# GpSimd's low parts of weight blocks wait for the layernorm that uses its last reciprocal root

### What does this kernel compute?

```python
for i in range(4):
    h = _ln(x, ln1_g[i], ln1_b[i])
    q, k, v = split(h @ w_qkv[i])                        # 16 heads of 64
    x = _mha(q, k, v) @ w_sa_o[i] + b_sa_o[i] + x
    h = _ln(x, ln2_g[i], ln2_b[i])
    q = h @ w_q[i]; k, v = split(ctx @ w_kv[i])          # ctx: 375 x 192
    x = _mha(q, k, v) @ w_ca_o[i] + b_ca_o[i] + x
    h = _ln(x, ln3_g[i], ln3_b[i])
    x = gelu(h @ w_ff1[i] + b_ff1[i]) @ w_ff2[i] + b_ff2[i] + x
tok = ctx @ W_proj + b_proj
routed = softmax(x @ tok.T / 16) @ tok
ps_n, in_n = _ln(x, ...), _ln(routed, ...)
u, r = sigmoid([ps_n, in_n] @ W_u + b_u), sigmoid([ps_n, in_n] @ W_r + b_r)
cand = tanh([r * ps_n, in_n] @ W_n + b_n)
out = _ln((1 - u) * x + u * cand, g_out, beta_out)
```

### What was edited?

GpSimd remembers which norm operation of VectorE uses the root that it took last, and waits for it before each low part.

```diff
+            norm_due = 0
             for job in POOL_ORDER:
                 kind = job[0]
                 if kind == "wl":
 
                     n = W_AT[job[1:]]
                     pool.wait_ge(w_high[stage_of(n)], stage_use(n))
+                    if norm_due:
+                        pool.wait_ge(ln_xn, norm_due)
                     for c0 in range(0, BLK, PIECE):
...
                 elif kind == "pow":
                     power(job[2], ln_var, DVE_NTH[("stat",) + job[1:]], ln_rstd)
+                    norm_due = DVE_NTH[("norm",) + job[1:]]
```

### Where does the old version spend its time?

One profiled execution on the slowest core, in us unless ns is written; L12 is line 12 of the kernel. 1 busy time (PEld: TensorE's weight loads), 2 busy tenths in 40 slices (PEclk: granted clock), 3 DMA queues, 4 the chain that ended last, 5 costly groups with the idle time before them and its releaser, 6 DMA issues.

```text
span 556.6 us, 12528 instructions; the slowest of 8 cores (549.0 to 556.6 us)
## 1 busy us (share of the span) xinstructions
PE 509.9 (92%) x4260; PEld 439.4 (79%) x4260; DVE 406.3 (73%) x791; ACT 336.3 (60%) x880; POOL 143.9 (26%) x201
## 2 busy tenths in 40 slices
PE   0499999999999989999999999997999999999874
PEld 0397978788988877889887987786987878889763
DVE  2578768786858769885667788877558678894865
ACT  2439668885458548775449477682358467774311
POOL 3003030124032513224214315225332230235200
PEclk9999999999999989999999999999999999999878
DMA  6622553232332233411622223312232121240200
GB/s 179 224 77 77 156 166 116 77 105 78 125 131 78 77 113 86 134 39 39 208 78 77 105 78 116 112 39 68 81 138 78 39 77 39 77 134 2 67 0 17
DMA packets 14989, 51.59 MB, mean 93 GB/s; under 512 B 1792, under 2 KB 2016, under 8 KB 14928
## 3 DMA queue, kind: packets, MB, share of 16 engines
q1 hardware_dynamic: 14928, 50.80, 28.6%
HBM read 50.57 MB, written 0.23 MB: 91 GB/s over the span
## 4 chain that ended last, share of the span: by engine, by line
PE 71%; DVE 10%; issue 6%; ACT 6%; DMA 5%; POOL 1%; SPq 0%; DVEq 0%; POOLq 0%; ACTq 0%
PE ps L555 9%; PE ps L722 8%; PE ps L541 8%; PE ps L542 7%; PE ps L543 7%; PE ps L746 6%; PE ps L582 5%; PE ps L588 5%; PE ps L583 5%; DMA stage<-weights 3%; ACT probs L850 3%; DMA values<-ctx_t 2%; PE ps L570 2%; PE ps L569 2%; PE ps L668 2%
## 5 line engine op out<-in xcount | busy, mean ns | idle before, releaser
L518 POOL TENSOR_TENSOR w_low<-stage,w_high 128x256 fp32r<-128x256 f32 x136 | 102.3, 783 | 251.7 <-ACT w_high L841 251.7
L850 ACT ACTIVATE probs<-ps,minus_max 112x112 f32<-112x112 f32 (+1 forms) x258 | 116.5, 500 | 35.9 <-DVE minus_max L1076 29.4
L841 ACT ACTIVATE w_high<-stage 128x1024 fp32r<-128x1024 f32 x78 | 82.6, 1072 | 25.9 <-DMA stage<-weights 12.0
L1076 DVE TENSOR_REDUCE minus_max<-ps 112x2 f32<-112x750 f32 x64 | 58.3, 933 | 13.4 <-PE ps L722 12.5
L555 PEld LDWEIGHTS ps<-ident,probs 112*125 112x125 f32 (+1 forms) x518 | 59.7, 175 | 10.5 <-issue 8.9
L582 PE MATMUL ps<-hT_high,w_high 128*128 128x224 f32 x256 | 65.3, 280 | 2.2 <-ACT values L841 1.4
L555 PE MATMUL ps<-ident,probs 112*125 112x112 f32 (+1 forms) x518 | 64.7, 271 | 2.0 <-DVE probs L1087 0.8
L583 PE MATMUL ps<-hT_high,w_low 128*128 128x224 f32 x256 | 64.6, 277 | 0.0
L850 ACT ACTIVATION_READ_ACCUMULATOR probs<-ps,minus_max 112x1 f32 x258 | 61.6, 242 | 0.0
L1014 DVE TENSOR_TENSOR w_low<-stage,w_high 128x1024 fp32r<-128x1024 f32 x44 | 54.0, 1234 | 9.2 <-ACT w_high L841 9.2
L508 POOL TENSOR_TENSOR rstd<-var_eps,minus_half 112x1 f32<-112x1 f32 x30 | 18.6, 620 | 143.7 <-DVE var_eps L986 143.6
(11 more groups left out here) (137 smaller groups left out, 1094.4 us busy)
## 6 DMA issues: line engine op xcount, KB each, us to landing
stage<-weights SPq DMA_DIRECT2D x78, 512.0 KB, 3.5
event_rows<-rows SPq DMA_DIRECT2D x14, 384.0 KB, 4.7
probs<-weights SPq DMA_DIRECT2D x4, 512.0 KB, 11.0
values<-ctx_t SPq DMA_DIRECT2D x2, 376.0 KB, 10.9
values<-weights SPq DMA_DIRECT2D x1, 512.0 KB, 11.8
kT<-weights SPq DMA_DIRECT2D x1, 512.0 KB, 12.3
X<-x SPq DMA_DIRECT2D x1, 224.0 KB, 3.3
out<-values SPq DMA_DIRECT2D x2, 112.0 KB, 1.9
```

What stands on the lines that cost most here:

```text
L518: last = nc.gpsimd.tensor_tensor(WL[:, slot_of(n), cc], stages[stage_of(n)][:, cc], WH[:, slot_of(n), cc].bitcast(F32), ALU.subtract)
L841: return nc.scalar.activation(o, i, ACT.Copy)
L850: last = nc.scalar.activation(p, s, ACT.Exp, bias=least, scale=scale, accum_out=total)
```

### How long did it take before?

| what | value |
|---|---|
| time, median of 3 runs | 557.13 us (555.49 to 558.97) |
| profiled execution, its own time | 558.21 us |
| its span, slowest core (core 1) | 556.6 us |
| spans of all cores | 549.0 to 556.6 us |
| TensorE busy | 509.9 us (92%) |
| VectorE busy | 406.3 us (73%) |
| ScalarE busy | 336.3 us (60%) |
| GpSimd busy | 143.9 us (26%) |
| GpSimd low parts (L518), 136 pieces | 102.3 us, 783 ns each |
| centring on VectorE (L1036), 26 times | 474 / 477 / 3465 ns (least, median, most) |
| norm on VectorE (L1042), 26 times | 475 / 485 / 2939 ns |
| chain that ended last | PE 71%, DVE 10%, issue 6%, ACT 6%, DMA 5%, POOL 1% |

### Faster or slower?

The kernel now needs 0.9% less time.

The kernel with the change takes 552.42 us (median of 7 runs) against 557.13 us before; the ratio is 0.991, with a 95% interval of 0.9892 to 0.9927, so 4.1 to 6.0 us less. One of the seven, at 613.93 us, fell in a slower state in which the cores of one die show a lower granted clock, and every ratio here is one of the other runs. The forecast was 551.3 us, in a range of 548.5 to 555.5 us.

What follows compares the result with a forecast made beforehand. TensorE was taken to bound the kernel, busy 92% of the span. Gains of 1.7 + 2.0 + 0.6 + 2.0 = 6.3 us, less half a microsecond for new collisions, gave 551.3 us, range 548.5 to 555.5 us.

Steps and rivals of the forecast that it cites:

- four terms: TensorE idle time to be saved: 1.7 and 2.0 us in layernorm 8, 0.6 us in layernorm 2, 2.0 us in layernorm 12.
- The collision: Layernorm 8: two VectorE norm operations take 2.93 and 2.94 us beside GpSimd's low part; each should fall to 0.48 us.
- Layernorm 8: TensorE idles 1.77 and 2.12 us behind the two stalled norm operations; nearly all should go, 1.7 and 2.0 us.
- The second term: Layernorm 8, second stalled norm operation: of TensorE's 2.12 us idle time, 2.0 us should go.
- Layernorm 2: Same collision (2.41 us) costs TensorE only 0.53 us; 0.6 us gain taken, as a copy behind it moves up too.
- Layernorm 12: Centring operation takes 3.46 us and TensorE idles 1.97 us; the wait moves the low part past it, 2.0 us gain.
- should end in time for the root: Last low part, now ahead of the last reciprocal root, was to delay nothing, the stretch moving up by nearly 3 us.
- the way to the other side: Moved low parts stall VectorE and the last root holds the final attention: gains lost plus 1 to 2 us, about 558.5 us.
- The sum: Whole kernel: 1.7 + 2.0 + 0.6 + 2.0 = 6.3 us gained, less half a microsecond.
- The half microsecond taken off: Deduction from the 6.3 us for moved low parts that now collide with VectorE's own splits and copies.
- The chances: Whole kernel: faster by over 1% 0.52, within 1% 0.43, slower by over 1% 0.05.

### Why the total was near while two of its four terms came to nothing

**Main cause: in layernorm 8 two norm operations on VectorE no longer run beside GpSimd's low part.** They took 2.93 and 2.94 us before and 0.48 us after, and TensorE no longer idles 1.77 and 2.12 us behind them. With the new wait in layernorm 8 alone the kernel took 552.4 us, as much as with the full change (552.42 us); with it everywhere else it took 558.4 us, a ratio of 1.0017 (0.9991 to 1.0043) to the kernel before. The whole measured gain of about 5 us is there. Only the first of the two low parts was held by the new wait. The second, on all eight cores, waited for ScalarE's high part of its block, whose load came late by then, and so it began after the norm too.

**The collision was read rightly.** The prediction said that the norm ends when the low part is done. When three pieces were added to GpSimd's low part behind the second root (4.83 us in all instead of 2.79), the same norm took 4.98 us instead of 2.94, on all eight cores. The Trainium skill, "SBUF — State Buffer", "Who interferes with whom", states that a VectorE instruction with two inputs in SBUF contends with a GpSimd instruction that reads SBUF, and that this is an exclusive lock under which one side blocks fully and is not merely slowed. The trace agrees that one side waits: the inputs of the norm lie in SBUF, GpSimd's time did not suffer (2.79 us), and VectorE's did.

**Layernorm 8: right, but too small.** The prediction took TensorE's idle times, 1.7 and 2.0 us, 3.7 in sum. Measured were 1.96 and 3.21 us by the stretches from one layernorm's statistics to the next. The second term was mis-sized, for two reasons. VectorE's jobs behind the stalled norm, a low part and the low half of the transposed activations, were late too: even on the four cores where TensorE's clock did not fall, the stretch went from 17.80 to 15.15 us, 2.65 us. On core 1 the transpose came 2.28 us earlier (2.68 us after the statistics instead of 4.96) and the matmuls that read the transposed activations 2.59 us (4.90 instead of 7.49). On the other four cores the clock fell behind the idle time of 2.12 us. On one of them it was granted at 0.54 and 0.57 in the next 3.8 us, that is about the lower of its two levels (1.2 and 2.4 GHz), and the stretch of these four was 1.2 us longer. With TensorE kept busy through the stall by nine discarded matmuls, all eight cores kept the clock and had 17.84 us, although the norm still took 2.98 us.

**Layernorm 2: 0.6 us forecast, nothing kept.** The step that failed was to count an earlier transpose and to give the moved low part no price: TensorE needs its block next. The stretch behind the first norm became 0.78 us shorter and the next 0.97 us longer. The low part began 3.08 us after the statistics instead of 1.78 and lasted 3.79 us instead of 2.80, as it now met VectorE's low part of another block: it ended 2.3 us later (1.30 and 0.99). TensorE's matmuls for the keys read this block. They now waited 0.60 to 0.63 us for it, on all eight cores, and started 7.01 to 7.03 us after the statistics, as before. That alone took the 0.78 us back. The rest is 0.6 us on the worst core and nothing on two. On the worst core it came with the staging buffer that the low part frees: the next weight load was issued 2.3 us later, on that core ScalarE waited 0.59 us for it, and the copy that feeds the next matmuls stood behind that high part in ScalarE's list.

**Layernorm 12: 2.0 us forecast, nothing kept on five of eight cores.** The step that failed was that the last low part "should end in time for the root, because the whole stretch moves up by nearly 3 us". The stretch did move up, by 2.10 us, and with it the root for batch entry 1 was wanted earlier; but the new wait held the low part until the first norm was done, 2.29 us after the statistics that this root needs, and the root was queued behind it. VectorE idled 2.82 us for it and the next stretch grew from 4.73 to 6.99 us. On the other three cores TensorE's clock had fallen before the change (granted at 0.53 over 3.6 us on one of them, behind an idle time of 1.97 us) and the stretch had been 6.06 to 6.16 us; they kept 1.2 us. The time shows nothing of that: with the wait everywhere but in layernorm 8 the kernel was not faster. With that root put ahead of the low part, and all else as in the change, the stretch was 4.85 us and the kernel took 550.27 us, a ratio of 0.987 (0.983 to 0.9909). The prediction had named this queue as the way to the other side, but gave it no price in the sum.

**The sum** was near (6.3 less 0.5, so 5.8 us, against 4.7 us between the medians) because errors cancelled, and that was luck: 1.5 us too little in layernorm 8 (5.17 less 3.7) and 2.9 us too much in layernorms 2 and 12 (2.6 us forecast, 0.35 us lost by the medians). The half microsecond taken off for new collisions with VectorE's own work was not measured by itself; the clearest one in the trace, in layernorm 2, made GpSimd's low part 0.99 us and VectorE's 0.54 us longer. The chances, 0.52 for over 1% and 0.43 for within 1%, were about even, and the measured 0.9% fell within 1%.

### What carries over to other kernels?

When an elementwise operation takes several times its usual duration, look at what the neighbouring engine does in just that time, and lengthen that work on purpose to be sure. A wait that moves a job out of another's way also moves whoever needs that job's own result, everything queued behind it in the same list and every buffer that it frees: price those three before counting the gain. Pull short jobs with a consumer on the chain (here the root) ahead of the long one.

### What did the runs show that I had not expected?

The block can last over many instructions. VectorE's norm (112x256) found no gap between GpSimd's four or seven back-to-back pieces, and the centring of layernorm 12 (3.46 us before) was caught although it had begun 0.42 us ahead of the low part, while GpSimd still computed a root. Yet in other places of the changed kernel VectorE got in between: in layernorm 2 its low part of 128x1024 took 1.75 us instead of 1.21 and GpSimd's 3.79 instead of 2.80, and at layernorm 4 a centring beside a low part took 0.80 us on core 3. What decides between the two was not tried and stays open.

An idle time of 2.12 us on TensorE was followed by a lower granted clock on four cores and not on the other four, in the same program at the same place, and it cost 1.2 us. In layernorm 12 an idle time of 1.97 us did so on three of eight cores, for 1.3 to 1.4 us. With the longer low part (4.15 us idle) all eight cores fell. It is one reason why the same kernel differs from core to core: the four stretches of 17.80 us and the four of about 19.0 us have nothing between them.
